# Four buffers of query products, pairwise sums of the last two rows, and the chain's first transitions ahead of the last sums

## What was changed

`qprod` gets four buffers in place of two. For rows 14 and 15, VectorE adds the products of the second half of each piece to those of the first half, in place, and TensorE sums only the first half; row 14's additions stand before VectorE's wait for row 15's key sums, row 15's behind the last solved row. TensorE makes the transitions of groups 0 and 1 ahead of the sums of row 15, after a wait for the copies of rows 0 to 14, and the additions of group 0 behind them.

```diff
+QSLOTS = 4
-        qprod = sa_("qprod", [P, 2, QPIECE, 2, P])
+        qprod = sa_("qprod", [P, QSLOTS, QPIECE, 2, P])
...
+        def paired(i):
+            return i >= SUB - 2
...
                 for n, s0, s1 in pieces(i):
-                    if n > 2:
-                        pool.wait_ge(qprod_used, n - 2)
+                    if n > QSLOTS:
+                        pool.wait_ge(qprod_used, n - QSLOTS)
                     for a in range(2):
                         last = nc.gpsimd.tensor_tensor(
-                            qprod[:, n % 2, 0:s1 - s0, a, :].rearrange("p s (h d) -> p s h d", d=DH),
+                            qprod[:, n % QSLOTS, 0:s1 - s0, a, :].rearrange("p s (h d) -> p s h d", d=DH),
...
+            def add_pairs(n, count):
+                half = -(-count // 2)
+                dve.wait_ge(qprod_ready, n)
+                V.tensor_tensor(qprod[:, n % QSLOTS, 0:count - half, :, :], qprod[:, n % QSLOTS, 0:count - half, :, :],
+                                qprod[:, n % QSLOTS, half:count, :, :], ALU.add).then_inc(qprod_paired, 1)
...
                     products(i + 1, 0, i)
+                if i == SUB - 1:
+                    for n, s0, s1 in pieces(SUB - 2):
+                        add_pairs(n, s1 - s0)
                 dve.wait_ge(kk_summed, i)
...
             V.memset(mst[:, 0, :], 0.0).then_inc(m_ready, 1)
+            for n, s0, s1 in pieces(SUB - 1):
+                add_pairs(n, s1 - s0)
...
                 for n, s0, s1 in pieces(i):
-                    pe.wait_ge(qprod_ready, n)
-                    for s in range(s0, s1):
-                        mm(o_bank, qprod[:, n % 2, s - s0, 0, :], ident[:, :], start=(s == 0), stop=(s == i - 1))
-                        last = mm(q_bank, qprod[:, n % 2, s - s0, 1, :], neg_ident[:, :], start=False,
-                                  stop=(s == i - 1))
+                    count = s1 - s0
+                    if paired(i):
+                        pe.wait_ge(qprod_paired, n - pieces(SUB - 2)[0][0] + 1)
+                        count = -(-count // 2)
+                    else:
+                        pe.wait_ge(qprod_ready, n)
+                    for s in range(count):
+                        ends = s1 == i and s == count - 1
+                        mm(o_bank, qprod[:, n % QSLOTS, s, 0, :], ident[:, :], start=(s0 + s == 0), stop=ends)
+                        last = mm(q_bank, qprod[:, n % QSLOTS, s, 1, :], neg_ident[:, :], start=False, stop=ends)
                     last.then_inc(qprod_used, 1)
...
-            sum_updates(SUB - 1)
-            pe.wait_ge(qo_sbuf, SUB)
...
+            pe.wait_ge(qo_sbuf, SUB - 1)
             for c in range(2):
                 pe.wait_ge(sub_in[c], 32)
                 transitions(c, c, [0, 1, 2, 3])
+            sum_updates(SUB - 1)
+            pe.wait_ge(qo_sbuf, SUB)
             additions(0, [0, 1, 2, 3])
```

More of the change, by code:

```diff
@@ L188, in build @@
          ab_exp, qkv_psum, qkv_ready, kss_ready, krn_ready, kn_ready, ab_ready, ak_ready, alpha_k_copied,
-         u_ready, solved, scratch_out, qk_ready, qdots_ready, qprod_ready, qprod_used, kprod_ready, kk_summed,
+         u_ready, solved, scratch_out, qk_ready, qdots_ready, qprod_ready, qprod_paired, qprod_used, kprod_ready, kk_summed,
          sub_zeroed, qo_psum, qo_sbuf, a_psum, a_masked, a_ready, m_psum, m_ready, staged, y_psum, y_ready, proj_psum,
@@ L198, in build @@
             qkv_psum qkv_ready kss_ready krn_ready kn_ready ab_ready ak_ready alpha_k_copied u_ready solved
-            scratch_out qk_ready qdots_ready qprod_ready qprod_used kprod_ready kk_summed sub_zeroed qo_psum
+            scratch_out qk_ready qdots_ready qprod_ready qprod_paired qprod_used kprod_ready kk_summed sub_zeroed qo_psum
             qo_sbuf a_psum a_masked a_ready m_psum m_ready staged y_psum y_ready proj_psum x_added gate_psum
```

## The program it belongs to

```python
def out_step(M, xs):
    qt, kt, vt = xs
    yt = jnp.einsum('bhnde,bhne->bhnd', M, qt)
    Mk = jnp.einsum('bhnde,bhne->bhnd', M, kt)
    kouter = kt[..., None, :]
    M = M - alpha * (Mk[..., None] * kouter) + beta * (vt[..., None] * kouter)
    return (M, yt)
# the same update, from the identity and from zero, gives each chunk's transition and addition
```

## The kernel as it stood

| | |
|---|---|
| median of 3 runs | 1729.92 us (1728.95 to 1731.65) |
| profiled execution, its own time | 1730.32 us |
| span of its records | 1728.6 us |
| busy share PE / DVE / ACT / POOL | 93% / 65% / 55% / 77% |
| solution of the rows, sums included | about 42 to 163 us |
| chain over the subchunks | 163 to about 250 us |
| TensorE busy, 94 to 106 and 106 to 118 us | 12.00 of 12.00 us each, granted clock 1.00 |
| TensorE busy, 148 to 158 us | 8.79 of 10.00 us, granted clock 1.00 |
| TensorE busy, 158 to 166 us | 6.89 of 8.00 us, granted clock 1.00 |
| GpSimd idle before `qprod`, until TensorE freed a buffer | 15.5 us in 7 waits |
| mean granted clock of TensorE, whole execution | 0.974 |

### Its profile

One profiled execution on the slowest core, in us unless ns is written; L12 is line 12 of the kernel. 1 busy time (PEld: TensorE's weight loads), 2 busy tenths in 40 slices (PEclk: granted clock), 3 DMA queues, 4 the chain that ended last, 5 costly groups with the idle time before them and its releaser, 6 DMA issues.

```text
span 1728.6 us, 29035 instructions
## 1 busy us (share of the span) xinstructions
PE 1611.9 (93%) x9952; PEld 697.6 (40%) x9952; DVE 1115.3 (65%) x1600; ACT 959.0 (55%) x1155; POOL 1336.3 (77%) x701
## 2 busy tenths in 40 slices
PE   3899997999799999999999999999999999999988
PEld 2798875666322222232232223222222322223326
DVE  6994556556666667667766676676677567677622
ACT  4000103333477777667666766666676676668752
POOL 5875223211399999999998998998899899899991
PEclk8999997999699999999999999999999999999999
DMA  2101100000110121111112001210211121111100
GB/s 78 37 21 28 39 25 19 28 19 9 22 16 13 14 41 18 17 14 38 13 14 42 13 17 15 41 13 13 37 18 14 13 44 15 15 20 31 16 4 25
DMA packets 60896, 40.16 MB, mean 23 GB/s; under 512 B 28720, under 2 KB 55888, under 8 KB 60752
## 3 DMA queue, kind: packets, MB, share of 16 engines
q1 hardware_dynamic: 60320, 38.10, 12.3%
q10 hardware_dynamic: 432, 0.21, 0.0%
HBM read 25.26 MB, written 4.37 MB: 17 GB/s over the span
## 4 chain that ended last, share of the span: by engine, by line
PE 70%; DVE 15%; issue 8%; DMA 4%; ACT 2%; POOL 1%; DVEq 0%; POOLq 0%; ACTq 0%
PE ps L1354 23%; PE ps L1341 7%; DVE cmax L967 5%; PE ps L1302 5%; PE ps L1316 4%; PE ps L1306 4%; PE ps L1240 3%; PE ps L1327 3%; DMA minus_max<-maxima 2%; PE ps L1194 2%; PE ps L1138 2%; DVE osum L988 2%; PE ps L1388 2%; DMA maxima<-m 2%; PE ps L1374 1%
## 5 line engine op out<-in xcount | busy, mean ns | idle before, releaser
L519 POOL TENSOR_TENSOR acc<-acc,pr 128x1024 f32<-128x1024 f32 x382 | 908.9, 2379 | 64.9 <-ACT pr L643 31.1
L967 DVE TENSOR_REDUCE cmax<-ps 128x1 f32<-128x1024 f32 x512 | 626.2, 1224 | 324.5 <-PE ps L1341 319.6
L643 ACT ACTIVATE pr<-ps 128x1024 f32<-128x1024 f32 x512 | 497.8, 1021 | 273.5 <-PE ps L1306 261.2
L1354 PE MATMUL ps<-pr,vt 128*64 128x512 f32 x2048 | 495.9, 604 | 11.5 <-DVE osum L988 8.5
L653 ACT ACTIVATE ps<-minus_max 128x1024 f32<-128x1024 f16 x256 | 263.2, 1028 | 86.0 <-DMA minus_max<-maxima 79.2
L1341 PE MATMUL ps<-khh,qhh 64*128 64x512 f16 x1024 | 206.1, 398 | 31.8 <-DVE cmax L967 30.1
L1354 PEld LDWEIGHTS ps<-pr,vt 128*64 128x64 f32 x2048 | 129.3, 136 | 262.4 <-issue 225.5
L1302 PE MATMUL ps<-qhh,khl 128*128 128x512 f16 x512 | 198.2, 387 | 5.3 <-issue 5.3
L1306 PE MATMUL ps<-qlm,kh 65*128 65x512 f16 x512 | 196.2, 383 | 0.2 <-DMA qlm<-maxima 0.2
L519 POOL TENSOR_TENSOR acc<-pr 128x1024 f32<-128x1024 f32 x64 | 150.7, 2354 | 9.6 <-ACT pr L643 9.6
L1316 PE MATMUL ps<-qhh,khl 128*128 128x512 f16 x512 | 154.1, 382 | 4.1 <-ACT ps L653 3.9
(11 more groups left out here) (180 smaller groups left out, 1976.8 us busy)
## 6 DMA issues: line engine op xcount, KB each, us to landing
minus_max<-maxima SPq DMA_DIRECT2D x64, 128.0 KB, 4.0
share<-inverses SPq DMA_DIRECT2D x14, 512.0 KB, 5.9
qhh<-qhh SPq DMA_DIRECT2D x64, 64.0 KB, 1.9
qlow<-qlm SPq DMA_DIRECT2D x64, 64.0 KB, 1.9
scratch<-ukk SPq DMA_DIRECT2D x32, 96.0 KB, 1.9
sub<-scratch SPq DMA_DIRECT2D x64, 48.0 KB, 1.8
ew<-in_ew SPq DMA_DIRECT2D x24, 128.0 KB, 2.2
x<-in_x SPq DMA_DIRECT2D x4, 256.0 KB, 5.1
```

The costliest lines, as they stand in the source:

```text
L519: nc.gpsimd.tensor_tensor(acc[:, c % 2, :, :], first, pr[:, j, :, :], ALU.add).then_inc(pool_acc, 1)
L643: nc.scalar.activation(pr[:, j, :, :], ps[:, 2 * (j % 2):2 * (j % 2) + 2, :], ACT.Exp).then_inc(p_ready, 1)
L967: V.tensor_reduce(cmax[:, c % 2, i // 2, i % 2:i % 2 + 1], ps[:, at:at + 2, :].rearrange("p b c -> p (b c)"), AX.X, ALU.max).then_inc(mx_f ...
L1354: last = mm(ps[DK * a:DK * (a + 1), OB, :], vt[:, t, :], pr[:, t // 2, a, :], start=(t < 2), stop=(t >= KT - 2))
```

## A guess before measuring

TensorE was taken as the bound around the change, its new order meeting the subchunks' loads; the first state near 160.7 instead of 165.27 us gave 1729.9 - 4.6 = 1725.3 us, between 1722.3 and 1728.3 us.

## Timing with the edit

The edit hardly moved the run time (-0.25%).

| | before | with the change |
|---|---|---|
| median, 20 runs each | 1727.70 us | 1723.58 us |
| ratio, 95% interval | | 0.9975 (0.9966 to 0.9984) |
| profiled execution, its own time | 1730.32 us | 1724.46 us |
| span of its records | 1728.6 us | 1722.7 us |
| TensorE records | 9952 | 9896 |

The account below looks back on a forecast made before the run.

Parts of the forecast that it names:

- the sum: Whole kernel: first state of the chain 4.6 us earlier, all behind it shifting too, 1729.9 - 4.6 = 1725.3 us.
- Row 14's sums take 0.223 us a product and end 3.35 us in: TensorE, row 14: pairing takes 28 sums to 14, 0.223 us per product, ending near 150.9 us.
- TensorE then idles some 3 us for the loads of the subchunks: TensorE behind row 14's sums: idle some 3 us until the first four loads are in at about 154.5 us.
- VectorE's added work fits into its idle time: VectorE ahead of row 15's subtraction: row 14's two additions take at most some 3 us, within 5.59 us idle.
- With four buffers GpSimd makes row 15's products at least 2 us earlier: GpSimd, row 15's products: made 2 us or more earlier with four buffers; before, it stood 5.66 us for one.
- Row 15's 17 products take 3.8 us: TensorE behind the second transitions near 155.3 us: row 15's 17 products in 3.8 us, ending near 159.2 us.
- The strongest way to a slower kernel: TensorE behind the 3 us pause: lower granted clock doubles some 10 us of work, 1735 us; chance of slower 0.07.
- Were the loads no bound: Start of the chain without waiting for the subchunks' loads: gain 6.3 us instead of 4.6, kernel at 1723.6 us.

## Afterwards

### Why the prediction held, and which of its steps did not

The kernel was predicted 4.6 us faster, at 1725.3 us; it became 0.25% faster, 1723.58 against 1727.70 us, 4.1 us. The kernel before came out 2.2 us under the 1729.92 us from which the sum started, in 20 runs instead of 3; without that shift the same gain gives 1725.8 us, so the forecast does not hang on it.

**Main cause.** The sums of the last two rows on TensorE are the path to the chain's first state, and the pairs halve them. The stage from row 14's first sum to the first state fell from 17.72 to 13.79 us. Taking the pairs out of the changed kernel raised it to 16.64 us and left a ratio of 0.9995 (0.9982 to 1.0009); putting the pairs on top of four buffers, with the old order, lowered it from 16.23 to 10.36 us and gave 0.9949 (0.9932 to 0.9966). Four buffers alone were worth 1.49 us of the stage. The new order, transitions of the first two groups of subchunks ahead of row 15's sums, gives part of it back: 3.43 us of the stage (13.79 against 10.36 us). For this part the stage is the evidence; the timed ratios, 0.9949 (0.9932 to 0.9966) with the old order and 0.9983 (0.9964 to 1.0003) for the whole change timed again, were taken on different chips, and their intervals just touch.

Point by point:

- *Row 14's sums take 0.223 us a product and end 3.35 us in.* Right: the last starts at 149.73 us, 3.13 us behind the first.
- *TensorE then idles some 3 us for the loads of the subchunks.* Right in kind and near in size: 2.36 us.
- *VectorE's added work fits into its idle time, row 14's two additions taking 3 us at most.* It fits, but the bound did not hold: they took 3.85 us, and GpSimd's products of row 15 went from 7.30 to 9.90 us: the additions and the products exclude each other. The bound was taken from a subtraction with one input in PSUM, and says nothing of an addition with both inputs in SBUF beside a running GpSimd product. With 1.81 us left ahead of the next subtraction it cost nothing here.
- *With four buffers GpSimd makes row 15's products at least 2 us earlier.* Right and far exceeded: they start at 141.30 us instead of 151.69 and end at 151.20 instead of 158.98.
- *Row 15's 17 products take 3.8 us.* Missed, the step that made the forecast gain too large: 4.5 us (154.58 to 159.09), since the granted clock was at half from about 152.5 to 155.9 us, behind the pause; the transitions ahead of them also took 2.17 us instead of 1.15. The two together are 1.7 us, but the first state came only 0.64 us late, at 13.79 us of the stage instead of the forecast's 13.15 (160.7 less 147.55). Luck hid the rest: the first loads were in 5.87 us into the stage where the pause of 3 us put them at 6.35, the two groups' transitions ran without the 0.4 us of waiting between them for which the sum had room, and copy and additions took 1.3 us where the sum had 1.5; in a second execution of the same kernel the stage was 14.21 us.
- *The strongest way to a slower kernel was that pause and a clock at half for 10 us of work.* The mechanism came true, its size did not: the clock was low for some 3.4 us, not for all the work behind the pause. With the pause filled by ten products that nobody uses the clock stayed at 1.00, and the part of the stage behind the loads shrank from 7.25 to 5.81 us: 1.44 us, not 10.
- *Were the loads no bound, the gain would be 6.3 us.* The prediction named the loads as the bound, but kept the order that meets them. With row 15's sums ahead of the transitions again, the sums run during the loads, and the stage shrinks by 7.36 us against the kernel before, 3.43 us more than with the whole change. The 7.36 us are about the 28 sums saved, at 0.223 us each, and the 1.21 us wait for GpSimd's products, which four buffers end. Of the 3.43 us some 1.4 are the clock's, by the run with the filled pause; the rest is that row 15's sums start only behind the loads.

What stays open: with two buffers and everything else the stage was 16.43 us; the clock stayed at half for over 6 us there, and row 15's last addition ended only 11.6 us into the stage. One trace shows it; no run tells whether the late products prolong the low clock, nor whether the pairs in the old order would do with two buffers.

### What to carry to other kernels

Before moving work ahead of other work to "hide" it, ask when its input lands: here transitions placed first met a load on its way, left TensorE idle for 2.36 us and slowed what came behind, where the sums would have filled exactly that time (10.36 against 13.79 us). Price a change that puts a pause on TensorE with the granted clock behind it, and read both from the windows. An engine's idle time is only free for an operation that doesn't take the other engine's way to SBUF: an addition of 0.96 us alone took 2.72 us beside GpSimd.

### What the hardware showed

- A pause of 2.36 us on TensorE, behind work at full clock, was followed by some 3.4 us at 1.2 GHz, and a pause of 2.41 us in another execution likewise. The fall did not always come at the first product: behind the pauses of 2.41 and 2.54 us (the latter with two buffers) the first 16 records still took 0.68 us, as at full clock, and the next 16 took 1.12 and 0.98 us. Behind a pause of 1.21 us before the change, and behind pauses of 0.81 and 0.36 us with the wait filled, the clock stayed at 2.4 GHz.
- Once low, the clock did not come back after the same time in every kernel: some 3.4 us in the changed kernel, over 6 us with two buffers, though TensorE was busy for 7.70 of the 8 us from 155 to 163 us.
- VectorE and GpSimd with all inputs in SBUF took as long as if they worked in turn: 2.72 us for an addition of 0.96 us, 2.88 us for a product of 1.96 us, and 1.21 us for the addition that came first.
- The time at which the first group's loads were in varied between executions of nearly equal kernels: the first transitions started 5.87, 5.92, 6.05 and 6.56 us into the stage.
